# Linear-attention stage of an AdaLN block: state summed in SBUF, denominators, key rows and v in a PSUM bank of their own

### What is the reference?

```python
h = _layernorm(x) * (1 + ca) + sa            # x: 8 x 1024 x 256
x = x + ga * attention(h, W_qkv, W_out)      # the part that the change touches
h = _layernorm(x) * (1 + cb) + sb
x = x + gb * ffn(h, ...)                     # shared expert + routed expert (argmax of h @ gate_w)

# attention: H = 16 heads, D = 16
q = (elu(q) + 1) * D ** -0.5
k = elu(k) + 1
# for each chunk of positions, in order:
attn = einsum('bhld,bhmd->bhlm', qi, ki) * causal
num = einsum('bhlm,bhme->bhle', attn, vi) + einsum('bhld,bhde->bhle', qi, S)
den = attn.sum(-1) + einsum('bhld,bhd->bhl', qi, Z)
S = S + einsum('bhmd,bhme->bhde', ki, vi)
Z = Z + ki.sum(axis=2)
out = num / maximum(den, 1e-6)
```

### What does the change do?

The state's contribution of each tile is now a matmul result in `pN[:, 1]` that DVE adds to `S_sum` in SBUF; GpSimd multiplies `S_sum` with the block mask into `S` at the end of its step. The freed bank `pR` takes the denominators, the key rows and v, so that q, k and x's transpose keep `pQ`. PE makes the denominators in the even step behind `spread` and ahead of the output projection, no longer at the step's end. DVE makes the key sums of pair `p+1` at the end of the odd step before it, and the denominators' reciprocal and widening ahead of the state; ACT runs `norm` ahead of `v_rows`; the gated output weights are made a step earlier, at the end of the queues' steps.

```diff
--- before.py
+++ after.py
...
     A = [sb(f"A{n}", [P, 4, 4, P]) for n in range(2)]
-    S = sb("S", [P, EC, P])
+    S, S_sum = sb("S", [P, EC, P]), sb("S_sum", [P, EC, P])
     den, den_inv = sb("den", [P, 2 * H]), sb("den_inv", [P, 2 * H])
...
     pN = ps("pN", [P, 2, EC, P])
-    pSt = ps("pSt", [P, 512])
     pO = ps("pO", [P, 512])
-    pQ = ps("pQ", [P, 512])
+    pQ, pR = ps("pQ", [P, 512]), ps("pV", [P, 512])
 
...
              "newton2 xn2_done lg_out sc_selected k_done_el q_el h2_scaled h2_done "
-             "mu2_kept q_spread norm2_ready below")
+             "q_spread norm2_ready below S_added")
     s = {n: sem(n) for n in names.split()}
...
                 wait(pe, "xn_done", pairs(b, p, 2))
-                wait(pe, "v_out", pairs(b, p - 1))
+                wait(pe, "k_done_el", pairs(b, p - 1))
                 for t in range(2):
...
                 wait(pe, "qz_done", pairs(b, p))
+                wait(pe, "v_out", pairs(b, p))
                 for t in range(2):
                     for c in range(EC):
-                        at = 2 * X + t * H + c * HC
-                        mm = pe.matmul(pO[:, at:at + HC], qz[p % 2][:, c, t * P:t * P + P], blocks[:, :, 0], start=True, stop=True)
+                        at = t * H + c * HC
+                        mm = pe.matmul(pR[:, at:at + HC], qz[p % 2][:, c, t * P:t * P + P], blocks[:, :, 0], start=True, stop=True)
                 mm.then_inc(s["den_done"], 1)
...
             def v(b, p):
-                wait(pe, "k_done_el", pairs(b, p))
+                wait(pe, "krow_out", pairs(b, p - 1))
                 for t in range(2):
...
                         l = slice(t * P, t * P + P)
-                        mm = mm3(pe, pQ[:, t * E:(t + 1) * E], (h_hi[:, c, l], h_lo[:, c, l]),
+                        mm = mm3(pe, pR[:, t * E:(t + 1) * E], (h_hi[:, c, l], h_lo[:, c, l]),
                                  (wq_hi[:, c, 2 * E:3 * E], wq_lo[:, c, 2 * E:3 * E]), c == 0, c == EC - 1)
...
                 wait(pe, "k_done_el", pairs(b, p))
-                wait(pe, "hlo", pairs(b, p + 1))
-                wait(pe, "q_el", pairs(b, p + 1))
+                wait(pe, "den_ok", pairs(b, p))
                 for t in range(2):
                     for c in range(EC):
-                        mm = pe.transpose(pQ[:, t * E + c * P:t * E + c * P + P], kT[p % 2][:, c, t * P:t * P + P], ident[:, :])
+                        mm = pe.transpose(pR[:, t * E + c * P:t * E + c * P + P], kT[p % 2][:, c, t * P:t * P + P], ident[:, :])
                 mm.then_inc(s["krow_done"], 1)
...
                 wait(pe, "krow_out", pairs(b, i // 2))
-                wait(pe, "state_out", tiles(b, i - 1))
                 for c in range(EC):
                     j = slice(c * HC // 2, (c + 1) * HC // 2)
-                    mm = pe.matmul(pSt[:, c * P:(c + 1) * P].rearrange("p (j e d) -> p j e d", j=HC // 2, e=2),
+                    mm = pe.matmul(pN[:, 1, c, :].rearrange("p (j e d) -> p j e d", j=HC // 2, e=2),
                                    krow[p % 2][:, t, c * P:c * P + P], v_pad[p % 2][:, t, j, 0:3:2, :],
-                                   start=i % TB == 0 and c == 0, stop=True, skip_group_check=True)
+                                   start=c == 0, stop=True, skip_group_check=True)
                 mm.then_inc(s["st_done"], 1)
...
                         spread(b, i - 1)
+                    if i % 2 == 0 and not last:
+                        denominators(b, p)
                     if not behind(2):
...
                             wait(pe, "wo_step", b * 3 + 3)
-                        if i % 2 and not last:
-                            free = ("den_ok", pairs(b, i // 2))
-                        elif 3 <= i - 1 < 3 + PB and not first:
+                        if 3 <= i - 1 < 3 + PB and not first:
                             free = ("lg_out", pairs(b - 1, i - 4))
...
                     if i % 2 and not last:
-                        qk(b, p + 1, E, "k_done", ("krow_out", pairs(b, p)))
+                        qk(b, p + 1, E, "k_done", ("q_el", pairs(b, p + 1)))
                     if not behind(1):
...
                         logits(b - 1, i - 3)
-                    if i % 2 == 0 and not last:
-                        if i < 3 or first:
-                            wait(pe, "x1_done", tiles(b, i - 2))
-                        denominators(b, p)
 
...
                 act.activation(v_pad[p % 2][:, :, :, :, :].rearrange("p t j x d -> p (t j) x d")[:, :, 0:3:2, :],
-                               pQ[:, :].rearrange("p (j e d) -> p j e d", j=2 * HP, e=2), ACT.Copy).then_inc(s["v_out"], 1)
+                               pR[:, :].rearrange("p (j e d) -> p j e d", j=2 * HP, e=2), ACT.Copy).then_inc(s["v_out"], 1)
 
...
                     behind = lambda lag: (first and i < lag) or (last and i >= lag)
-                    if i == 2 and not last:
-                        wait(act, "pr_done", tiles(b, -1))
-                        wait(act, "wo_step", b * 3 + 1)
-                        apart(act, noted, b)
-                        act.activation(wo_hi[:, :, :], wo_gated[:, :, :], ACT.Copy).then_inc(s["wo_step"], 1)
                     if not behind(1):
...
                             wait(act, "st_done", tiles(b, i - 3))
-                            act.activation(krow[p % 2][:, :, :].rearrange("p t e -> p (t e)"), pQ[:, :], ACT.Copy).then_inc(s["krow_out"], 1)
+                            act.activation(krow[p % 2][:, :, :].rearrange("p t e -> p (t e)"), pR[:, :], ACT.Copy).then_inc(s["krow_out"], 1)
                         else:
...
                         else:
+                            norm(b, p + 2)
                             v_rows(b, p + 1, i)
-                            norm(b, p + 2)
                     if not behind(1):
...
                         act.activation(o_hi[j % 2][:, :, :], pN[:, 0, :, :], ACT.Copy).then_inc(s["ohi"], 1)
+                    if i == 1 and not last:
+                        wait(act, "pr_done", tiles(b, -1))
+                        wait(act, "wo_step", b * 3 + 1)
+                        apart(act, noted, b)
+                        act.activation(wo_hi[:, :, :], wo_gated[:, :, :], ACT.Copy).then_inc(s["wo_step"], 1)
                     if 2 <= i < 2 + PB and not first:
...
                     p = i // 2
-                    if i == 1 and not last:
-                        wait(pool, "wo_step", b * 3)
-                        apart(pool, noted, b)
-                        pool.tensor_tensor(wo_gated[:, :, :], wo_raw[:, :, :], ga[:, bass.ds(b, 1), :].broadcast_to([P, EC, E]),
-                                           ALU.mult).then_inc(s["wo_step"], 1)
                     if not last:
...
                         spread_q(b, p + 1, 1, tiles(b, i))
+                    if not last and (not first or i):
+                        wait(pool, "S_added", tiles(b, i - 1))
+                        apart(pool, noted, b)
+                        pool.tensor_tensor(S[:, :, :], S_sum[:, :, :], blocks[:, :, :].rearrange("p (o h) v -> p o (h v)", o=1).broadcast_to([P, EC, P]),
+                                           ALU.mult).then_inc(s["state_out"], 1)
+                    if i == 0 and not last:
+                        wait(pool, "wo_step", b * 3)
+                        apart(pool, noted, b)
+                        pool.tensor_tensor(wo_gated[:, :, :], wo_raw[:, :, :], ga[:, bass.ds(b, 1), :].broadcast_to([P, EC, E]),
+                                           ALU.mult).then_inc(s["wo_step"], 1)
 
...
                     behind = lambda lag: (first and i < lag) or (last and i >= lag)
-                    if i == 2 and not last:
-                        wait(dve, "wo_step", b * 3 + 2)
-                        dve.tensor_tensor(wo_lo[:, :, :], wo_gated[:, :, :], wo_hi[:, :, :], ALU.subtract).then_inc(s["wo_step"], 1)
                     if i == 2 and not first:
...
                         if i % 2 == 0:
-                            sum_k(b, p)
                             split(b, p + 1)
...
                         k_sum(b, p + 1, i)
+                    if i % 2 == 0 and not last:
+                        wait(dve, "den_done", pairs(b, p))
+                        dve.tensor_scalar(den[:, :], pR[:, 0:2 * H], DEN_MIN, None, ALU.max).then_inc(s["den_ok"], 1)
+                        wait(dve, "den_ok", pairs(b, p))
+                        dve.reciprocal(den_inv[:, :], den[:, :]).then_inc(s["den_inv"], 1)
+                        wait(dve, "den_inv", pairs(b, p))
+                        wait(dve, "spread_done", tiles(b, i - 1))
+                        dve.tensor_copy(den_wide[:, :, :].rearrange("p t (h d) -> p (t h) d", d=D),
+                                        den_inv[:, :].rearrange("p (h o) -> p h o", o=1).broadcast_to([P, 2 * H, D])).then_inc(s["den_widened"], 1)
                     if not behind(1):
...
                         wait(dve, "st_done", tiles(b, j))
```

(25 more changed lines are left out.)

### Where does the old version spend its time?

How to read it: one execution, slowest core, us unless ns; L and a number is a source line. 1 busy time by engine, 2 the same in 40 slices (tenths; PEclk the granted TensorE clock), 3 DMA queues, 4 the chain that set the end, 5 groups by cost and what they waited for, 6 DMA issues and landing times. The chain is left out here.

```text
span 1654.5 us, 31862 instructions
## 1 busy us (share of the span) xinstructions
PE 1359.3 (82%) x10035; PEld 1143.3 (69%) x10037; DVE 747.0 (45%) x1478; ACT 637.4 (39%) x1149; POOL 791.4 (48%) x689
## 2 busy tenths in 40 slices
PE   2577888878887878884289977989999989988997
PEld 0466676767676767673178766877787778776886
DVE  4265645555555555551577651212121112114766
ACT  0344555555555555552223222323333323222332
POOL 1223444545454545453206766565655565514564
PEclk7688989899989999986599998999999989998998
DMA  6500020202020202000404544434444434413543
GB/s 203 199 2 1 14 71 8 78 6 76 6 76 6 76 6 76 6 25 26 127 26 131 169 128 171 165 125 157 163 163 152 153 127 164 152 61 101 163 141 107
DMA packets 94617, 157.63 MB, mean 95 GB/s; under 512 B 7512, under 2 KB 72536, under 8 KB 94304
## 3 DMA queue, kind: packets, MB, share of 16 engines
q1 hardware_dynamic: 59872, 99.70, 18.1%
q0 software_dynamic: 11008, 33.57, 6.2%
q10 hardware_dynamic: 23680, 23.60, 4.4%
HBM read 103.85 MB, written 52.99 MB: 95 GB/s over the span
## 5 line engine op out<-in xcount | busy, mean ns | idle before, releaser
L1448 POOL TENSOR_TENSOR w_hi<-raw,nought 128x1024 fp32r<-128x1024 f32 x64 | 121.2, 1893 | 186.2 <-DMA raw<-in_rw 172.7
L1585 DVE TENSOR_TENSOR r_prod<-r_U,r_act_g 128x512 f32<-128x512 f32 x84 | 58.1, 692 | 266.6 <-ACT r_act_g L1547 266.6
L1504 PE MATMUL r_D<-w_down,aT 128*128 x672 | 159.2, 380 | 1.7 <-ACT r_ys L1561 1.7
L1450 POOL TENSOR_TENSOR w_lo<-raw,w_hi 128x1024 fp32r<-128x1024 f32 x64 | 151.5, 2368 | 5.0
L1547 ACT ACTIVATE r_act_g<-r_G 128x512 f32<-128x512 f32 x84 | 50.1, 597 | 247.3 <-PE r_U L87 247.3
L695 POOL TENSOR_SCALAR_AFFINE_SELECT A<-A 128x1536 f32<-128x1536 f32 x64 | 99.0, 1547 | 77.4 <-ACT A L632 77.4
L1504 PEld LDWEIGHTS r_D<-w_down,aT 128*128 128x128 f32 x672 | 121.2, 190 | 15.3 <-issue 2.3
L85 PE MATMUL pQ<-h_hi,wq_lo 128*128 128x256 f32 x264 | 87.7, 332 | 39.3 <-DVE h_lo L731 27.2
L1063 POOL DMA_INDIRECT slot_rows<-s_to_scale,s_where x64 | 72.7, 1136 | 85.6 <-DVE s_where L1214 67.7
L677 POOL TENSOR_TENSOR qz<-qT,k_sums 128x512 f32<-128x512 f32 x32 | 40.9, 1279 | 149.0 <-DVE k_sums L757 149.0
L669 POOL TENSOR_TENSOR q_odd_even<-qT,odd_even 128x256 f32<-128x256 f32 x132 | 78.9, 621 | 60.5 <-DVE qT L746 59.8
(11 more groups left out here) (212 smaller groups left out, 3943.2 us busy)
## 6 DMA issues: line engine op xcount, KB each, us to landing
raw<-in_rw SPq DMA_DIRECT2D x64, 512.0 KB, 5.4
w_down<-in_rw SPq DMA_DIRECT2D x32, 512.0 KB, 3.7
slot_rows<-X SPq DMA_DIRECT2D x24, 512.0 KB, 6.4
r_rows<-slot_rows ACTq DMA_DIRECT2D x44, 256.0 KB, 2.9
slot_results<-r_ys ACTq DMA_DIRECT2D x42, 256.0 KB, 2.9
X<-in_x SPq DMA_DIRECT2D x8, 1024.0 KB, 12.5
h_rows<-h POOLq DMA_DIRECT2D x32, 256.0 KB, 2.6
s_rows<-h_rows SPq DMA_DIRECT2D x16, 512.0 KB, 4.4
```

The lines of the kernel that those rows point to most:

```text
L1448: pool.tensor_tensor(w_hi[:, k, w], raw[k][:, w], nought[:, :].broadcast_to([P, W3]), ALU.add).then_inc(w_lead, 1)
L1450: pool.tensor_tensor(w_lo[:, k, w], raw[k][:, w], w_hi[:, k, w], ALU.subtract).then_inc(w_ready, 1)
L1504: mm = pe.matmul(pD[:, 0:E], aT[k % 2][:, j, :], w_down[:, bass.ds(slot, 1), j * E:(j + 1) * E].rearrange("p a w -> p (a w)"), start=j == ...
```

### How long did it take before?

| what | value |
|---|---|
| median of 3 runs | 1647.79 us (1646.26 to 1655.34) |
| the profiled execution: its time | 1656.63 us |
| the profiled execution: its span | 1654.5 us |
| mean granted TensorE clock | 0.916 |
| PE busy | 1359.3 us (82%) |
| PE weight load busy | 1143.3 us (69%) |
| GpSimd (POOL) busy | 791.4 us (48%) |
| DVE busy | 747.0 us (45%) |
| ACT busy | 637.4 us (39%) |
| DMA | 157.63 MB, mean 95 GB/s |

### Faster or slower?

Change in run time: +8.6%.

The changed kernel takes 1793.52 us (median of 4 runs, 1792.09 to 1795.72) against 1647.55 us (median of 4, 1646.26 to 1655.34): the ratio is 1.086, with a 95% interval of 1.0822 to 1.0897. The profiled spans are 1792.1 and 1654.5 us. All of the difference lies in the attention: its last output projection starts at 891.8 instead of 754.7 us, 137.1 us later, of 137.6 us in the span.

A forecast was written before the change was run, and what follows sets the result against it. The prediction took the attention to be bound by PE's program order and its waits: 17.4 us lost per batch, about 122 over seven batches, less 12, gives +110 us, thus 1758 us, range 1690 to 1795.

The forecast's parts named there:

- The even step after FFN work: Two even steps per batch: PE's denominators, now ahead of the output projection, need `qz`; q starts some 6.7 us late.
- The other even steps: Other two even steps per batch: `qz` waits for key sums that follow o_lo; q is about 3 us late.
- The odd steps: Two per batch: k 1.8 us earlier after q; other two: masked S behind FFN work costs that gain plus 0.8 us.
- the terms: Per attention batch: 2 x 6.7 + 2 x 3.0 - 2 x 1.8 + 2 x 0.8 = 17.4 us lost.
- the deduction: 12 us taken off the seven batches' loss of about 122 us, for unseen overlaps and a better clock.
- the two closed gaps: PE's gaps in each attention pair, odd and even step; if both close, 1.8 us return in each of 32 pairs.
- the case in which PE never waits for `qz`: Strongest way to the other side: `qz` early enough, both gaps close, about 58 us back, 1590 us; faster had chance 0.09.

The follow-up runs named there:

- both edits: The changed kernel with denominators back at the end of the step on PE and DVE, and the mask multiply on DVE: 1616.21 us, ratio 0.9759.

### Why the direction was right and the size too small

The main cause: the change puts two products of GpSimd on PE's path, the key-sum product `qz` (because the denominators now stand ahead of the output projection) and the masked state (because the mask went to GpSimd), and GpSimd makes both only after the multiplies and the store that it does for the FFN. PE waits 148.3 us for `qz` and 40.9 us for the state, where neither wait existed; the three largest waits of before in this stage, 84.3 us together, all but go. With GpSimd's queue alone reordered, these products ahead of the FFN work, the kernel took 1644.57 us instead of 1793.52. With the denominators back at the step's end and the mask on DVE it took 1616.21 us. Below, an even step makes q of the next pair and an odd step its k and v; "after FFN work" means that GpSimd had the FFN multiplies and the store in the step before.

**The even step after FFN work.** The forecast read from the trace before that `qz` would end some 7 us after the projection used to start, and put q 6.7 us late. The wait was there as forecast, 6.90 and 6.96 us. But q came 8.8 us late: from the scores to q it took 16.0 us (435.25 to 451.24) instead of 7.2 (391.79 to 399.00). PE was idle for 6.9 us of it instead of 1.9, and busy for 9.1 instead of 5.4. Of these 3.7 us more, 1.06 are the denominators at full clock; the other 2.7 are TensorE's lower clock (0.68 granted over this stretch, 1.00 before).

**The other even steps.** Forecast 3.0 us, measured 3.2: scores to q took 9.1 us (461.43 to 470.56) instead of 5.9 (411.23 to 417.11), with 2.15 us of wait for `qz`, released by the key sums, as forecast. That is the first even step of a batch; in the second it was 2.7 us (480.54 to 491.86, before 348.17 to 356.80).

**The odd steps.** Forecast 1.8 us earlier from q to k, measured 1.7 (5.2 us instead of 6.9), of which 0.6 are waits and 1.1 the denominators that left this stretch. Forecast that the mask takes it back behind FFN work and 0.8 us more; measured 14 waits of about 2.9 us (40.9 us in all), and 0.7 us more from q to the sums (417.83 to 427.55, before 377.94 to 386.98). The sums behind that wait then ran at the lower clock, which was not in the forecast.

By pairs, from the scores of one even step to those of the next, in one batch of each kernel:

| pair | before | after | more | forecast |
|---|---|---|---|---|
| 0 | 18.1 | 19.1 | 1.0 | 1.2 |
| 1 | 22.6 | 27.7 | 5.1 | 3.8 |
| 2 | 21.1 | 32.9 | 11.8 | 7.5 |
| 3 | 19.4 | 26.2 | 6.7 | 4.9 |

The pattern is the forecast one, and the excess is largest in pair 2, which holds a wait of 6.96 us for `qz` and one of 2.95 us for the state. This batch of before ran at a granted clock of 1.00, that of after at 0.81; over seven batches, at 0.94, the difference is 18.4 us a batch, where the terms summed to 17.4.

**That the sum came so near is in part luck.** Two things are missing in the terms, and they nearly cancel. Before, the denominators stood between q and k (399.00 and 405.86 us in this step):

```profile
401.31 1.04 PE L398 MATMUL pO<-blocks,qz 128*128 128x8 f32 x8
```

The forecast charged about 1 us for them ahead of q in each even step and took nothing off behind q, where they no longer run; its 1.8 us from q to k rest on two waits (1.61 and 0.34 us). That is 4 us a batch too much; without it the terms held 13.4 us. Measured are 11.2 us of idle time and 7.2 us of slower matmuls a batch, and for the latter the terms had nothing.

**The step that failed** is the deduction: 12 us were taken off for unseen overlap and "a better clock", and slower matmuls had no term. The clock became worse, 0.81 instead of 0.94 over seven batches, since PE now stands still and then starts slow. Four stretches of the changed kernel around the wait of 6.9 us (length, PE busy, granted clock, DMA share, GB/s):

```profile
430.50:437.20 6.70, 6.70 (x54) 0.77 0.00 0
437.20:444.10 6.90, 0.00 (x1) 0.73 0.45 151
444.10:451.20 7.10, 7.09 (x57) 0.54 0.65 222
451.20:457.00 5.80, 5.69 (x56) 1.00 0.00 0
```

In the 7.1 us behind the wait the clock is 0.54, near the lower of its two levels (1.2 and 2.4 GHz): the eight denominator matmuls take 1.88 us instead of 1.06, the 32 of the sums 1.94 instead of 1.08. Only then does it rise to 1.00. Slower matmuls like these are 50.4 us of the 128.7 us that seven batches lost, and they come back with the waits: with both edits PE was busy 476.9 us there instead of 542.3, with the same instructions. The Trainium skill, "TensorE: Matmul & The Clock Gate", Part 1, says that a gate passes only part of the clock's pulses, by how busy PE has lately been; by that rule a wait is paid twice, and the trace agrees.

The range (1690 to 1795 us) held the measured 1793.52 us only at its upper end. The loss is 146.0 us where 110 were forecast. Of the 36 us between, 12.0 are the deduction, 6.9 are what seven batches lost beyond the terms (128.7 against 121.8), and 8.9 lie outside the seven batches, in the first batch and the last part, which were left out (the spans differ by 137.6 us). The remaining 8.4 us are the profiled execution of before, which ran 9.1 us over the median.

**The price of a wait was missed again in the experiments.** With the denominators put back alone the kernel took 1698.48 us, with 1735 to 1765 expected; with the mask moved to DVE alone it took 1706.11 us, with 1725 to 1755 expected. Both expectations counted waits and not the clock behind them. With both edits it took 1616.21 us, with 1625 to 1660 expected. The mask's move removed 42.0 us of idle time in seven batches and 35.7 us of matmul time.

**What had been expected of the two closed gaps** holds in its direction only. The forecast named 58 us for the case in which PE never waits for `qz`. With the denominators at the step's end and the mask on DVE, what remains of the change is worth 39.9 us (1616.21 us against 1656.13 us of the kernel before in the same runs, 2.4%). Neither gap closed as forecast. In the odd steps the waits for `den_wide` and the key rows (32.6 and 8.4 us) became waits of 10.1 us for `den_wide` and 21.3 us for `den`, which frees the new bank for the key rows. In the even steps the 14 waits for `X`, behind the key sums in DVE's queue (27.0 us before), became 14 waits for the logits' copy behind them (23.7 us), and PE still waits 31.0 us for h_lo, 24.7 before. Which part of the change earned the 39.9 us was not taken apart.

### What carries over to other kernels?

Before an instruction moves forward in one queue, look up when its producer's queue reaches the producer, and what stands ahead of it there: a product that was made with slack may sit behind work of another stage, and that work may itself be waiting for a third engine. Where GpSimd makes something that TensorE will wait for, give it the place ahead of work that is needed only later; that reorder alone was worth 149 us here. And price a wait of TensorE by its idle time and by the slower matmuls after it, here 78.3 and 50.4 us in seven batches.

### What did the runs show of the hardware?

Waits much shorter than 7 us can be followed by the lower clock too. After the 2.95 us wait for S the sums' 32 matmuls took 1.94 us instead of 1.08. After the 2.15 us wait the eight denominator matmuls still took 1.06 us, but the sums 2.3 us later took 1.94 us. It is not so each time: in the kernel before, two waits of 2.31 us for h_lo were followed by projection matmuls of 0.28 us in one batch (from 356.80 us) and of 0.41 us in the next (from 437.92 us).

The scan of DVE depends on what GpSimd runs beside it. Two scans of 128x256 took 3.33 us beside two multiplies of GpSimd in the kernel before, 2.43 us in the changed one where only the second ran beside a multiply, and 1.39 us where GpSimd was idle, which holds for both kernels:

```profile
373.06 1.27 POOL L704 TENSOR_TENSOR h2s<-xn,sc 128x512 f32<-128x512 f32 x1 [4.63 <-ACT xn L577]
373.16 3.33 DVE L757 TENSOR_TENSOR_SCAN k_sums<-kT,k_carry,zero_row 128x256 f32<-128x256 f32 x2
```

```profile
435.98 2.43 DVE L756 TENSOR_TENSOR_SCAN k_sums<-kT,k_carry,zero_row 128x256 f32<-128x256 f32 x2
...
436.60 1.27 POOL L693 TENSOR_TENSOR h2s<-xn,sc 128x512 f32<-128x512 f32 x1 [6.57 <-ACT xn L571]
...
482.09 1.39 DVE L756 TENSOR_TENSOR_SCAN k_sums<-kT,k_carry,zero_row 128x256 f32<-128x256 f32 x2
```

The median of one scan with a carry fell from 1691 to 751 ns, since half as many of them run beside a multiply; its operands did not change. The Trainium skill, "SBUF — State Buffer", section "SBUF: two separate sides", says that DVE and GpSimd share a pair of ports that one of them holds for a whole instruction, also where the DVE operation has two inputs in SBUF; the traces agree in that the long scans are those beside a multiply of GpSimd.
